# Moving one of two sorts out of the first stage: lane steps into the attention groups, cross-lane steps between relation table tiles

### What does this kernel compute?

```python
# layer 0: attention over edges, summed by dst
s = leaky_relu(scores_src[src] + scores_trg[dst]); exp_s = exp(s - max(s))
out = segment_sum(proj[src] * exp_s / denom[dst], dst)
# ... linear attention mix, slice attention ...
# layer 1: relational messages, summed by src
xt = einsum('ni,rio->rno', x, weight)          # the "relation table", 8 x 6250 rows of 256
messages = xt[edge_type, dst]
out = segment_sum(messages, src)
# ... mix, then a mixture of 8 experts
```

### Which lines change?

The first stage now only counts and packs the src keys and stores them unsorted in DRAM; it sorts by dst alone, and its plan is "rows, rows, sort". Attention loads the src keys and does one lane step at the end of each group from the third on (66 steps and a last signal), then stores them. For the room, the ring of one-hot tiles goes from three to two, and the distances are written in place into `at_wide` in place of `at_dist`. The relation table is written out without a loop; between its tiles stand the 112 further steps, two or three to a tile, with the 15 turns through TensorE and ScalarE. `keep_edges` is gone. The fill of `moe_in` is issued earlier.

```diff
 def early_plan():
-    plan = ["sort"] * (2 * COUNTED) + ["rows", "sort"] * (2 * SORTED)
+    plan = ["sort"] * (2 * COUNTED) + ["rows", "rows", "sort"] * SORTED
...
-                    for s in range(2):
-                        shift, tile_of = ((16, m.tile_src), (13, m.tile_dst))[s]
-                        buf = [keys[2 * s], keys[1]]
+                    for s in range(1):
+                        shift, tile_of = 13, m.tile_dst
+                        buf = [keys[2], keys[1]]
...
+def exchange(dve, from_keys, to_keys, j, lo=0, hi=FS):
+    i = from_keys[:, lo:hi].rearrange("p (k two j) -> p k two j", two=2, j=j)
+    o = to_keys[:, lo:hi].rearrange("p (k two j) -> p k two j", two=2, j=j)
+    dve.tensor_tensor(o[:, :, 0, :], i[:, :, 0, :], i[:, :, 1, :], ALU.min)
+    return dve.tensor_tensor(o[:, :, 1, :], i[:, :, 0, :], i[:, :, 1, :], ALU.max)
...
 def attend(nc, m, row_i, node_f, acc, smax):
-        hot = [sb(f"at_hot{u}", [128, G, P], F32) for u in range(3)]
+        hot = [sb(f"at_hot{u}", [128, G, P], F32) for u in range(2)]
...
+                def local_sort():
+                    dve.wait_ge(s_keys, 16)
+                    at = 0
+                    for ph in LOCAL:
+                        for b in range(ph - 1, -1, -1):
+                            exchange(dve, keys[at], keys[1 - at], 1 << b)
+                            dve.drain()
+                            at = 1 - at
+                            if b > 0:
+                                yield
...
+                        yield
...
+                sorter = local_sort()
+                due = lambda n: min(max(n - 2, 0), steps + 1)
...
+                    for k in range(due(n), due(n + 1)):
+                        next(sorter, None)
...
+def table_plan():
+    plan, done, sort_steps = [], 0, SORTED - sum(LOCAL)
+    for n in range(NT):
+        plan.append("rows")
+        while done < sort_steps * (n + 1) // (NT - 2) and done < sort_steps:
+            plan.append("sort")
+            done += 1
+    return plan + ["sort"] * (sort_steps - done)
...
 relation_table, vector:
+                    for ph in ACROSS:
+                        c = keys[at]
+                        for q in range(4):
+                            dve.tensor_scalar(c[:, Q * q:Q * q + Q], c[:, Q * q:Q * q + Q], m.flip[:, ph - 10:ph - 9],
+                                              None, ALU.mult).then_inc(s_cols, 1)
+                        dve.drain()
+                        yield
+                        from_keys = turned
+                        dve.wait_ge(s_copied, 4 * (2 * (ph - 12) + 1))
...
+                        dve.wait_ge(s_copied, 4 * (2 * (ph - 12) + 2))
+                        exchange(dve, turned, keys[1 - at], FS // 2)
...
 relation_table, tensor:
+                def turn_keys(t, from_keys):
+                    for q in range(4):
+                        pe.wait_ge(s_cols, 4 * t + q + 1)
+                        if 4 * t + q >= 2:
+                            pe.wait_ge(s_copied, 4 * t + q - 1)
+                        for k in range(4):
+                            at = 128 * k
+                            mm = pe.transpose(p_k[q % 2][:, at:at + 128], from_keys[:, Q * q + at:Q * q + at + 128],
+                                              m.ident[:, :])
+                        mm.then_inc(s_turned, 1)
...
-            keep_edges(nc, m, kept_row, kept_node, row_src[:, :], node_src[:, :])
```

More of the change, by code:

```diff
@@ L500, in sort_work @@
                         k = buf[1 - at]
[L501 to L510, removed]
+                        dve.wait_ge(s_kept, 16)
+                        half = FS // 2
+                        low, high = keys[0][:, 0:half], keys[0][:, half:FS].bitcast(BF16)
+                        for h in range(2):
+                            dve.tensor_scalar(bits(low), bits(buf[at][:, half * h:half * h + half]), shift, LANES - 1,
+                                              ALU.logical_shift_right, ALU.bitwise_and)
+                            dve.drain()
+                            dve.tensor_copy(high[:, half * h:half * h + half], bits(low))
+                            dve.drain()
+                        dve.drain().then_inc(s_node_t, 1)
                         for q in range(4):
@@ L1110, in attend @@
         NQ = len(parts)
+        keys = [sb(f"at_keys{u}", [128, FS], F32) for u in range(2)]
+        s_keys, s_local, s_left = sem("at_s_keys"), sem("at_s_local"), sem("at_s_left")
+        steps = sum(LOCAL)
         with m.block() as block:
@@ L1225, in step @@
                         for q, gs in parts:
-                            if g == gs[-1] and not (isinstance(n, int) and n + 3 >= NG):
-                                one_hot(n + 3, v, gs)
+                            if g == gs[-1] and n + 2 < NG:
+                                one_hot(n + 2, n % 2, gs)
+                    for k in range(due(n), due(n + 1)):
+                        next(sorter, None)
                 in_rings(dve, step)
@@ L1698, in relation_table @@
         row = [sb(f"rt_row{u}", [P, R, C], F32) for u in range(2)]
+        keys = [sb(f"rt_keys{u}", [128, FS], F32) for u in range(2)]
+        turned = sb("rt_turned", [128, FS], F32)
         p_t = [ps(f"rt_p_t{u}", [128, 512]) for u in range(2)]
         p_w = [ps(f"rt_p_w{k}", [128, 512]) for k in range(4)]
+        p_k = [ps(f"rt_p_k{k}", [128, 512]) for k in range(2)]
         s_w, s_xn, s_tr, s_xt, s_mm, s_even, s_odd = (sem("rt_" + x) for x in (
@@ L1703, in relation_table @@
         s_out = [sem(f"rt_s_out{u}") for u in range(2)]
+        s_keys, s_cols, s_turned, s_copied = (sem("rt_" + x) for x in ("s_keys", "s_cols", "s_turned", "s_copied"))
+        plan = table_plan()
         with m.block() as block:
@@ L1708, in _ @@
                     sp.dma_start(w[:, c, :, :], a["L1_gnn_weight"][:, 128 * c:128 * c + 128, :].rearrange("r p o -> p r o")).then_inc(s_w, 16)
-                def step(n, u):
+                sp.dma_start(keys[0][:, :], m.src_keys).then_inc(s_keys, 16)
+                for n in range(NT):
                     sp.wait_ge(s_even, n + 1)
                     sp.wait_ge(s_odd, n + 1)
-                    sp.dma_start(m.table1.rearrange("(n r) c -> n r c", r=R)[bass.ds(n * P, P), :, :],
-                                 row[u][:, :, :]).then_inc(s_out[u], 16)
@@ L1716, in _, with copies @@
-                in_units(sp, step, NT)
+                    sp.dma_start(m.table1.rearrange("(n r) c -> n r c", r=R)[n * P:n * P + P, :, :],
+                                 row[n % 2][:, :, :]).then_inc(s_out[n % 2], 16)
                 for u in range(2):
                     sp.wait_ge(s_out[u], NT // 2 * 16)
-            def copies(eng, copy, n, u, k0, s_copied):
-                if later(n):
-                    eng.wait_ge(s_out[u], rounds(n - 2, u, 16))
+            def copies(eng, copy, n, k0, s_done):
+                if n >= 2:
+                    eng.wait_ge(s_out[n % 2], 16 * (n // 2))
@@ L1732, in norm @@
                         act.wait_ge(s_tr, n - 1)
[L1733 to L1743, removed]
+                    act.activation(xn[n % 2][:, :], m.x[:, n, :], ACT.Identity, scale=m.rstd[:, n:n + 1],
+                                   bias=m.nmr[:, n:n + 1]).then_inc(s_xn, 1)
@@ new lines, in row_work, with take @@
+                def row_work():
+                    norm(0)
+                    for n in range(NT):
+                        if n + 1 < NT:
+                            norm(n + 1)
+                        copies(act, act.copy, n, 0, s_even)
+                        yield
+                def take(t):
+                    for q in range(4):
+                        act.wait_ge(s_turned, 4 * t + q + 1)
+                        to = turned[:, Q * q:Q * q + Q].rearrange("l (b p) -> l b p", b=4)
+                        if t == TURNS - 1:
+                            to = turned[:, :].rearrange("l (p b) -> l b p", b=16)[:, 4 * q:4 * q + 4, :]
+                        act.copy(to, p_k[q % 2][:, :].rearrange("l (b p) -> l b p", b=4)).then_inc(s_copied, 1)
@@ L1745, in _, with sort_work @@
+                def sort_work():
+                    for ph in ACROSS:
+                        yield
+                        take(2 * (ph - 12))
+                        for b in range(ph - 12, -1, -1):
+                            yield
+                        take(2 * (ph - 12) + 1)
+                        for k in range(11):
+                            yield
+                    take(TURNS - 1)
+                    yield
+                weave(plan, sort=sort_work(), rows=row_work())
             @block.vector
@@ L1746, in _, with copy_xt @@
             def _(dve):
-                def copy_xt(n, u):
+                def copy_xt(n):
                     dve.wait_ge(s_tr, n + 1)
-                    if later(n):
+                    if n >= 2:
                         dve.wait_ge(s_mm, (n - 1) * 4)
[L1751 to L1758, removed]
```

(105 more changed lines are left out.)

93 lines of the change are left out of this document (48 added, 45 removed).

### What did one profiled run look like?

How to read it: one execution, slowest core, us unless ns; L and a number is a source line. 1 busy time by engine, 2 the same in 40 slices (tenths; PEclk the granted TensorE clock), 3 DMA queues, 4 the chain that set the end, 5 groups by cost and what they waited for, 6 DMA issues and landing times. The chain is left out here.

```text
span 8204.3 us, 89050 instructions
## 1 busy us (share of the span) xinstructions
PE 5653.5 (69%) x25066; PEld 3855.2 (47%) x25066; DVE 5255.5 (64%) x11911; ACT 1847.4 (23%) x4446; POOL 3425.7 (42%) x3440
## 2 busy tenths in 40 slices
PE   5876665455555555517779788888899999950991
PEld 2445454333333333313454344444777777750661
DVE  7889988677777777773332266666666666661333
ACT  0332232333333333312222100000222222210220
POOL 0000000777777777710000255555666677625005
PEclk8987777677777777759989899999899999865996
DMA  2120000555555555530013322222233333232123
GB/s 73 41 87 7 1 1 3 129 130 131 129 130 130 130 131 130 128 56 3 5 44 128 124 70 68 70 73 76 84 89 92 91 96 95 84 76 75 59 64 106
DMA packets 310161, 664.01 MB, mean 81 GB/s; under 512 B 77964, under 2 KB 173950, under 8 KB 303213
## 3 DMA queue, kind: packets, MB, share of 16 engines
q0 software_dynamic: 180352, 455.22, 21.9%
q1 hardware_dynamic: 129367, 203.60, 7.2%
HBM read 545.66 MB, written 112.70 MB: 80 GB/s over the span
## 5 line engine op out<-in xcount | busy, mean ns | idle before, releaser
L1889 POOL DMA_INDIRECT ag_rows<-table,row_src x1612 | 1586.1, 984 | 2085.5 <-POOLq L955 1098.2
L1121 POOL DMA_INDIRECT at_rows<-table,row_dst x1612 | 1596.1, 990 | 491.0 <-issue 466.0
L1257 PE MATMUL at_p_a<-at_rows,at_hot 128*125 128x264 f32 x3224 | 1138.1, 511 | 956.1 <-issue 944.9
L1257 PEld LDWEIGHTS at_p_a<-at_rows,at_hot 128*125 128x125 f32 x3224 | 708.3, 246 | 1144.6 <-issue 1004.0
L2249 PE MATMUL mo_p_e<-ag_rows,ag_hot 128*125 128x256 f32 x2192 | 660.8, 427 | 268.2 <-DVE acc L2094 235.0
L1222 DVE TENSOR_TENSOR acc<-acc,at_p_a 125x264 f32 x1612 | 686.6, 426 | 247.1 <-PE at_p_a L1257 101.6
L2094 DVE TENSOR_TENSOR acc<-acc,mo_p_e 125x256 f32 x1096 | 458.3, 418 | 515.1 <-PE mo_p_e L2249 322.7
L2249 PEld LDWEIGHTS mo_p_e<-ag_rows,ag_hot 128*125 128x125 f32 x2192 | 397.8, 202 | 486.2 <-DVE acc L2094 384.4
L1998 DVE TENSOR_TENSOR mo_prod<-mo_far,mo_twice 125x256 f32<-125x256 f32 x1600 | 579.2, 417 | 50.5 <-issue 43.9
L1084 POOL PARTITION_ALL_REDUCE sb_top<-sb_top x1 | 0.4, 397 | 1420.9 <-DVE sb_top L1055 1420.9
L1209 DVE TENSOR_TENSOR at_rows<-at_rows 128x1024 f32<-128x1024 f32 x496 | 495.3, 1019 | 21.8 <-ACT at_rows L1167 21.0
(11 more groups left out here) (460 smaller groups left out, 9854.8 us busy)
## 6 DMA issues: line engine op xcount, KB each, us to landing
at_wide<-node_t SPq DMA_DIRECT2D x124, 406.2 KB
table<-rt_row SPq DMA_DIRECT2D x50, 1000.0 KB
at_rows<-table,row_dst POOLq DMA_INDIRECT x1612
ag_rows<-table,row_src POOLq DMA_INDIRECT x1612
moe_in<-ones SPq DMA_DIRECT2D x1, 13440.0 KB
ex_space<-moe_in SPq DMA_DIRECT2D x105, 128.0 KB, 2.2
moe_out<-ex_space SPq DMA_DIRECT2D x105, 128.0 KB, 1.7
table<-row SPq DMA_DIRECT2D x50, 128.9 KB
```

Source lines behind the costliest of these rows:

```text
L1121: pool.indirect_dma_start(out=rows[n % 3][:, g, :], out_offset=None, in_=m.table0, in_offset=bass.IndirectOffsetOnAxis(ap=row_i[:, n * G + ...
L1257: pe.matmul(p_a[k % BANKS][0:P, 0:TW], hot[n % 3][:, g, :], rows[n % 3][:, g, :], start=True, stop=True).then_inc(s_agg, 1)
L1889: pool.indirect_dma_start(out=rows[:, i % RING, j, :], out_offset=None, in_=m.table1, in_offset=bass.IndirectOffsetOnAxis(ap=row_i[:, 2 * ...
```

### What were the times without the change?

| | |
|---|---|
| median of 3 runs | 8199.6 us |
| the profiled execution's own time | 8206.27 us |
| its span | 8204.3 us |
| PE / DVE / ACT / POOL busy | 5653.5 / 5255.5 / 1847.4 / 3425.7 us |
| L435 and L436, DVE `min` and `max` of the keys, both sorts | 388.9 and 388.7 us |
| L1121, POOL indirect gathers of attention, 1612 | 1596.1 us busy, 990 ns each, 491.0 us idle before them |
| L1785, PE relation table, 800 records | 357.1 us busy, 32.7 us idle before them |
| first stage ends, attention starts (first gather) | about 1448 us |
| last gather of attention starts | 3534.0 us |
| relation table matmuls | 4243.4 to 4642.7 us |

### Faster or slower?

New time over old: 0.9892, so faster.

The changed kernel took 8099.58 us (median of 4 runs, 8091.15 to 8126.94) against 8193.41 us (median of 4) of the kernel before: ratio 0.9892, 95% interval 0.9865 to 0.9920. The profiled execution of it has a span of 8089.4 us, 114.9 us less than that of before (8204.3).

The account below looks back on a forecast made before the run. It took VectorE to limit the mix, TensorE the projection tiles and relation table, GpSimd attention. Sum: 8200 - 115 (mix) - 10 (projection) + 38 (attention) + 120 (table) - 8 (list read back) = 8225 us, range 8110 to 8330.

Parts of the forecast that it names:

- a slight loss: Whole kernel: likeliest case, 8225 us, the sort moving to a stage where TensorE has no room; chance of slower 0.51.
- I put that chain at 29.5 us: Mix: with half the steps a pair falls from 34 to 29.5 us, its TensorE-ScalarE-VectorE chain; 25 pairs give about 115 us.
- the strongest way to the other side: Mix: TensorE's gaps shrink, clock rises from 0.77 toward 1.00, pair 26.5 us, stage gives 190 us; kernel about 8150 us.
- a pair is also a chain in which a step can stand: Mix: besides VectorE's work, a pair is a chain over TensorE, ScalarE and VectorE, put at 29.5 us.
- The projection tiles: 10 us forecast: First stage: TensorE busy 133.09 of 150 us, but a step still stands in the tile's own chain; 10 us gained.
- The relation table: 120 us forecast: Table, TensorE's at 357.1 of 400 us busy: 15 turns wait for VectorE's flip or last exchange; 120 us lost.
- the size of a turn: Relation table: each of 15 turns estimated at 8 us, the transposes small and the waits not.
- Attention: 38 us forecast: Attention, paced by GpSimd: a 2.3 us step overshoots VectorE's 1.6 us wait by 0.7; 48 us less 10, 38 lost.
- The 10 us of running ahead: Attention: GpSimd runs ahead by some 10 us, taken off the 48 us that steps cost over 66 groups.
- Reading the list back: 8 us forecast,: Reading the list back was to save 8 us.

### Why was the prediction wrong?

The forecast was 8225 us, a slight loss, on the argument that a sort leaves a stage where a chain of nearly equal length stands behind it and enters one where TensorE has no room. The kernel became 1.1% faster, 8099.58 us, some 125 us below the forecast. Of these, 75 us are the mix and 39 us the relation table. In order of weight:

**The main cause: the chain in the mix is far shorter than VectorE's work was.** With ten sort steps to a pair of tiles VectorE set the pace at 35.1 us. Halving them gave 27.2 us: 190 of the 204 us by which attention's first gather came earlier (the 24 periods total 842.7 us before, 652.6 after). In a kernel with the whole change, but the steps of the stage packed ten to a pair and then none, the first packed pairs took 35.3, 34.1, 33.2, 36.0 us, as before to 0.1 us, and the free ones 23.9 us each. So the number of steps beside a pair is the cause, and not the earlier fill or anything else that left this stage.

**The step that failed: "I put that chain at 29.5 us".** This term gave 115 us for 25 pairs, by a pair of 34 us that falls to 29.5; measured were 35.1 and 27.2. The forecast names two numbers beside the 29.5: TensorE's 21.7 us of work in a pair, at a granted clock of 0.77, and its wait of 146.4/20 = 7.3 us for the normalised tile, together 29.0. That the 29.5 was made from them is likely, but the forecast does not say so. Both were read while VectorE set the pace, and neither is the chain's own. With five steps a pair the wait was 4.1 us and with none 3.5; TensorE's work in a pair was 20.2 and 18.2 us. A second wait, for the normalised `mq_mn` from VectorE, fell from 2.7 to 0.6 us. The clock is the smaller part: one group of eight matmuls went from 594 to 392 ns each, 1.4 us a pair, and the clock of the stage was 0.87, and 0.93 with no steps. In the kernel before, that group fell into a stretch at the lower of the two levels (1.2 and 2.4 GHz) in 22 of 25 pairs, where TensorE had waited 1.9 to 4.2 us just ahead; in the changed kernel it ran at the upper in all pairs but the first. The forecast named shorter gaps, a higher clock, a pair of 26.5 us and 190 us from the stage as the strongest way to the other side, and gave it too little weight: it is nearly what happened, 27.2 us.

**That a pair is also a chain in which a step can stand** was right, and it is why five steps still cost 3.3 us a pair: with the step put between the two slots of row work, so that it follows the sums and precedes the normalisation, the same work took 29.7 us a pair and the kernel 8164.01 us.

**The projection tiles: 10 us forecast, 8.6 won there, and more lost again.** Five tiles of before took 7.9 to 9.8 us in place of 6.4; with half the steps none did, and with the steps packed as before five did again (7.9 to 9.9). But the fill that is now issued ahead of them held one tile back by 20.4 us, which the forecast had not priced. Up to the first pair the stage is all the same 8.2 us shorter, since it also gained 20 us ahead of the first tile and behind the last. A kernel with the fill at its old place was not run.

**The relation table: 120 us forecast, 81.1 measured.** The sign and the place were right, the size of a turn was not: 8 us each were estimated, mostly waits for VectorE. With the exchanges kept and the turns but the last left out the table took 426.7 us, and with the turns kept and all but 8 of 105 exchanges left out 454.3, against 399.3 before. The turns cost 55.0 / 15 = 3.7 us each. Most of it, as I read the trace, is the passage itself, four quarter copies of 0.62 us on ScalarE behind the transposes; in the changed kernel TensorE's transposes waited for VectorE only 16.7 us in all, about 1.1 us a turn. The other 26 us come with the exchanges: about 16 in three tiles where a turn stands right behind them (17.9 to 18.1 us for 12.2 to 12.7), so there the wait that was forecast is real, and about 6 in seven tiles with three steps and no turn (8.9 us for 8.0).

**Attention: 38 us forecast, 38.8 measured, the cause half right.** The argument was that a step of 2.3 us is 0.7 longer than VectorE's wait of 1.6 us for rows, 48 us in 66 groups, less 10 us that GpSimd runs ahead. In the groups with steps VectorE's wait is indeed gone, and most of these groups took 17.7 us for 16.8. Without steps the stage took 2087.9 us, for 2085.9 before. But GpSimd does not wait for it: it was idle between gathers for 491.0 us before and 491.0 after. Its gathers were busy 1634.9 us for 1596.1, and that is the whole loss. VectorE's scaling of rows, 1.2 us on two inputs in SBUF, now starts 0.10 us ahead of a gather and not 0.94, and a gather that starts inside it takes the time left of it plus 0.82 us: 1.94 us for 1.10. That is 0.84 us a group, about what a step of 2.4 us is longer than the wait. The 10 us of running ahead are shown by no run: with the steps spread over all groups the stage took 2130.9 us, and with steps of about the same length and other operands 2128.0. That the sum came out within 1 us is therefore in part luck. The Trainium skill, in "SBUF — State Buffer", section "SBUF: two separate sides", describes the pair of ports that VectorE and GpSimd share as "an **exclusive lock**, not a bandwidth split": a VectorE instruction with two inputs in SBUF and a GpSimd instruction that reads SBUF exclude each other, and whichever starts first holds the pair to its end. The traces agree: gathers that started inside a scaling, or inside a sort step, took the time left of it plus 0.82 us, gathers inside additions that read PSUM 0.94 to 0.96 us. That the scaling moved because VectorE no longer waits for the rows is read from the traces; a step at another point of the group was not tried.

**Reading the list back: 8 us forecast,** 6.1 measured from the last table matmul to the first relational gather.

### What carries over to other kernels?

When an engine is taken off the limit, do not put the chain behind it together from waits and durations measured while that engine made the others wait: TensorE's wait for the normalised tile fell from 7.2 to 4.1 us a pair and its matmuls from 594 to 392 ns. Leave the work out for some of the repetitions and read the floor; the packed and free pairs of one run gave both ends, 35 and 23.9 us. And where GpSimd's gathers pace a stage, look at their mean duration and not only at who waits: VectorE's spare time is free for filling only as long as its long instructions with two inputs in SBUF do not move to where a gather starts.

### What did the runs show of the hardware?

- The granted clock of one stage was 0.77, 0.83 to 0.84, 0.87 and 0.93 with VectorE's steps ten to a pair, five between the slots, five behind the slots, and absent; the same 128x256 matmul was 594, 392, 392 and 392 ns. Position alone (0.84 against 0.87) changed it.
- A gather issued by GpSimd takes 0.95 us. If it starts while VectorE runs an instruction of 1.2 us on 128x1024 float32 with both inputs in SBUF, it takes the time left of that plus 0.82 us, up to 1.96 us in the changed kernel. Gathers that started inside an accumulation that reads PSUM took 0.94 to 0.96 us.
- A gather held in this way does not show as GpSimd's idle time: changes of 45 us in a stage's length appeared only in the mean duration of its gathers, 990 to 1018 ns.
